# State-space norm in tiles 2 to 5: channel groups added on VectorE, two products instead of eight on TensorE

## The chip, the core and the metric

The kernel runs on one core of one Trainium2 chip: TensorE (PE in the rows), VectorE (DVE), ScalarE (ACT), GpSimd (POOL) and the DMA queues, which SyncE (SP) issues here. The metric is the device time of one execution in microseconds; the time of a kernel is the median over its runs.

## What is computed

The reference is one transformer layer on 16 x 64 tokens of width 512: a cross-attention block, a state-space block and a mixture-of-experts feed-forward block, each on the normalised input and added to it. The change lies in the last lines of the state-space block, for 1024 channels:

```python
y = y.reshape(b, L, D_INNER) * silu(z)
mu = y.mean(-1, keepdims=True)
var = ((y - mu) ** 2).mean(-1, keepdims=True)
y = (y - mu) * jax.lax.rsqrt(var + LN_EPS) * ln_g + ln_b
return y @ W_out
```

## The kernel before

All numbers are float32. The 1024 tokens are eight tiles of 128 (t = 0 to 7). In the state-space block channels lie on the partitions: a tile's `y[q]` is 128 partitions x 8 channel groups x 128 tokens (MC = 8). Each engine has its program written out by hand, in the `step` functions of `tensor`, `scalar`, `vector` and `gpsimd`, one call per tile, and it goes through it in that order; engines meet only at semaphores. Nothing reorders the work.

The loop over tiles is a software pipeline. In step t TensorE finishes tile t and works ahead for tiles t + 1 (pair products) and t + 2 (projections). Between these stand pieces of the shared expert of the feed-forward block, `shared(t, place)`, places 0 to 5: the down product of the unit before (L1276), then the up products of this one (L1294). ScalarE applies a silu to each unit (L1439), VectorE multiplies by the other half (L1695), and the next place's down product waits for that on `s_hs`. In tiles 2 to 5 places 1 to 5 all hold a unit (tile 4 place 0 too).

The part around the norm, in the order of step t:

- VectorE `gated` (L1666 to L1668) makes the gated y and raises `s_y`; then `states_wanted` (L1588), the first distance of the chunk work of tile t + 1 (L1624), the multiplication of place 3 (L1695), and `centred` (L1673), which subtracts the mean.
- TensorE, after the up products of place 3: `mean` (L1235), eight 128x128 products with a matrix of 1/1024 that add into one bank, so every partition gets each token's mean. Then `projection_x` for tile t + 2 (L1116), which waits for ScalarE's silu of the convolution (L1387, `s_xc`); place 4, with the time-step products (L1142) between; `output` (L1244 for y times W_out, then L1251, eight products of the squares with one column, for the variance); place 5 (L1276, L1294).
- ScalarE: `pair_weights` (L1429), an activation table load and `convolved` (L1387), place 3's silu (L1439), the copies of `projection_x`, `magnitudes` of tile t + 2 (L1404 and L1405, which wait for TensorE's L1142), and only then `squares` (L1464), which writes the squares of the centred y and raises `s_sq`; then place 4's silu.
- VectorE after `centred`: `inside_chunks` of tile t + 1 for distances 1 to 4. Each distance is a product (L1631), a weighted copy (L1637) and an add (L1638). Then place 4's multiplication (L1695), `output` (L1678 to L1561: the variance column, a root from GpSimd, the scaled result, the next norm, ending in `xf`), and place 5.

Of the kernel before, what the change touches and what calls it, by code (L numbers as in the profile page):

```python
# [20 lines left out]
ALU = mybir.AluOpType  # L21
# [3 lines left out]
P = 128  # L25
# [5 lines left out]
NT = N // P  # L31
# [6 lines left out]
MC = C // P  # L38
# [727 lines left out]
def state_space(nc, d, c, sb, sem, ps, xres, w_in_a, s_w_in, xf_d, xfp, logits, s_xf_d, s_zero_d, load_ahead, a):  # L766

    B_DT, B_CB, B_OUT, B_VAR, B_TR = 3, 3, 0, 1, 1
# [17 lines left out]
    FIRST_PAIRS = 5  # L786
# [36 lines left out]
    y = [sb(f"y{q}", [P, MC, P]) for q in range(2)]  # L823
# [4 lines left out]
    st = sb("st", [P, MC, NK * NS])  # L828
# [6 lines left out]
    hT = [sb(f"hT{q}", [P, PT]) for q in range(2)]  # L835

    sq = vT[:].rearrange("p (m t) -> p m t", m=MC)
    xfp = [xfp[0], sb("xfp1", [P, KD, PT]), xfp[1]]

    def xfT_tile(t):  # L840
# [64 lines left out]
    s_sT = sem("B_sT")  # L905
    s_y2 = sem("B_y2")
    s_y = sem("B_y")
    s_mean = sem("B_mean")
    s_yc = sem("B_yc")
    s_sq = sem("B_sq")  # L910
    s_vcol = sem("B_vcol")
    s_out = sem("B_out")
    s_xf = sem("B_xf")
# [13 lines left out]
    def flat(t):  # L927
        return t[:].rearrange("p m t -> p (m t)")

    def banks(a, b):  # L930
        return ps[:, a:b, :].rearrange("p b n -> p (b n)")
# [138 lines left out]
    def tensor(pe):  # L1070
# [160 lines left out]
        def mean(t, q):  # L1231

            pe.wait_ge(s_y, t + 1)
            for m in range(MC):
                mm = nc.tensor.matmul(ps[:, B_OUT, 0:P], c["ones_over_c"][:], y[q][:, m, :], start=(m == 0),  # L1235
                                      stop=(m == MC - 1))
            mm.then_inc(s_mean, 1)

        def output(t, q):

            pe.wait_ge(s_gain, MC)
            pe.wait_ge(s_yc, t + 1)
            for m in range(MC):
                mm = nc.tensor.matmul(ps[:, B_OUT, :], y[q][:, m, :], w_out[:, m, :], start=(m == 0), stop=(m == MC - 1))  # L1244
            mm.then_inc(s_out, 1)
            if t + 2 < NT:

                pe.wait_ge(s_pr, 6 * t + 18)
            pe.wait_ge(s_sq, t + 1)
            for m in range(MC):  # L1250
                mm = nc.tensor.matmul(ps[:, B_VAR, 0:1], sq[:, m, :], c["ones_over_c"][:, 0:1], start=(m == 0),  # L1251
                                      stop=(m == MC - 1))
            mm.then_inc(s_vcol, 1)

        def ffn_input_transposed(t):
# [42 lines left out]
        def step(t, q, more, more2):  # L1298
# [21 lines left out]

            shared(t, 3, half_the_pairs if more else None)
            mean(t, q)
            if more2:
                projection_x(t + 2, q)
# [192 lines left out]
    def vector(dve):  # L1517
# [15 lines left out]
        def chain(t, *instructions):  # L1533
            for ins in instructions:
                ins.then_inc(s_chain, 1)
            done["chain"] += len(instructions)
            dve.wait_ge(s_chain, OWN_C * t + done["chain"])

        def back(t, *instructions):
            for ins in instructions:  # L1540
                ins.then_inc(s_back, 1)
            done["back"] += len(instructions)
            dve.wait_ge(s_back, OWN_B * t + done["back"])

        def chunks(t):
            return t[:].rearrange("p m (k t) -> p (m k) t", t=Q)
# [3 lines left out]
        def statistics(n, t):  # L1550
            stand_alone(dve)
            nc.vector.bn_stats(bst[n][:], xres[:, t, :]).then_inc(s_bst, 1)
            bst_done[0] += 1
            dve.wait_ge(s_bst, bst_done[0])
            stand_alone(dve)
            nc.vector.bn_aggr(mv[n][:], bst[n][:]).then_inc(s_var[n], 1)

        def normalise(n, dst, t, s_out):
            dve.wait_ge(s_var[n], t + 1)
            dve.wait_ge(s_rstd[n], t + 1)  # L1560
            nc.vector.tensor_scalar(dst[:], xres[:, t, :], mv[n][:, 0:1], rstd[n][:], ALU.subtract,  # L1561
                                    ALU.mult).then_inc(s_out, 1)
# [29 lines left out]
        def softplus(t):  # L1592

            dve.wait_ge(s_pos, t + 1)
            dve.wait_ge(s_ln, t + 1)
            front(t, nc.vector.scalar_tensor_tensor(t0[:], t1[:], 1.0, t0[:], ALU.subtract, ALU.subtract),
                  nc.vector.tensor_tensor(dts[:], pos[:], dts[:], ALU.add))
            front(t, nc.vector.tensor_tensor(dts[:], dts[:], t0[:], ALU.subtract))
            assert done["front"] == OWN_F, done
# [10 lines left out]
        def inside_chunks(t, q, distances):  # L1610
            def weight(j):

                return cbw[:, j, :].rearrange("p (k t) -> p k t", t=Q).unsqueeze(1)[:, :, :, j:Q].to_broadcast(
                    [P, MC, NK, Q - j])

            def four(t, j):
                return t[:].rearrange("p m (k t) -> p m k t", t=Q)[:, :, :, j:Q]

            for j in distances:
                if j == 0:  # L1620
                    done["chain"] = 0
                    dve.wait_ge(s_v, 8 * t + 1)
                    dve.wait_ge(s_cbw, t + 1)
                    chain(t, nc.vector.tensor_tensor(four(y[q], 0), four(v[0], 0), weight(0), ALU.mult))  # L1624
                    dve.wait_ge(s_dec, 8 * t + 8)
                    continue
                new, old = v[j % 2], v[(j - 1) % 2]
                if j >= 2:

                    dve.wait_ge(s_vend, 8 * t + j - 1)  # L1630
                nc.vector.tensor_tensor(chunks(new)[:, :, j:Q], chunks(dec)[:, :, j:Q],  # L1631
                                        chunks(old)[:, :, j - 1:Q - 1], ALU.mult).then_inc(s_v, 1)
                dve.wait_ge(s_v, 8 * t + j + 1)
                if t == 0:

                    dve.wait_ge(a.s_f1_mm, NT)
                chain(t, nc.vector.tensor_tensor(four(tmp, j), four(new, j), weight(j), ALU.mult))  # L1637
                chain(t, nc.vector.tensor_tensor(chunks(y[q])[:, :, j:Q], chunks(y[q])[:, :, j:Q],  # L1638
                                                 chunks(tmp)[:, :, j:Q], ALU.add))
# [20 lines left out]
        def offset_added(t):  # L1660
            done["back"] = 0
            back(t, nc.vector.tensor_tensor(xres[:, t, :], xres[:, t, :], b_out[:], ALU.add))

        def gated(t, q):
            dve.wait_ge(s_y2, t + 1)
            back(t, nc.vector.tensor_tensor(flat(v[1]), flat(prod[q]), banks(0, 2), ALU.mult))  # L1666
            back(t, nc.vector.tensor_tensor(y[q][:], y[q][:], v[1][:], ALU.add))
            nc.vector.tensor_tensor(y[q][:], y[q][:], zs[q][:], ALU.mult).then_inc(s_y, 1)  # L1668

        def centred(t, q):  # L1670
            dve.wait_ge(s_mean, t + 1)
            dve.wait_ge(s_y, t + 1)
            nc.vector.tensor_tensor(y[q][:], y[q][:], ps[:, B_OUT, 0:P].unsqueeze(1).to_broadcast([P, MC, P]),  # L1673
                                    ALU.subtract).then_inc(s_yc, 1)
# [15 lines left out]
        def shared(t, place):  # L1690
            n = unit.get((t, place))
            if n is None:
                return
            dve.wait_ge(s_sl, n + 1)
            nc.vector.tensor_tensor(hT[n % 2][:], hT[n % 2][:], ps[:, B_UP, PT:2 * PT], ALU.mult).then_inc(s_hs, 1)  # L1695
            if n == UN:
                shared_added(0)
# [19 lines left out]
        def chunks_finished(t, q):  # L1717
            done["chain"] = 2 * FIRST_PAIRS - 1
            inside_chunks(t, q, range(FIRST_PAIRS, Q))
            skip(t, q)  # L1720

        def step(t, q, more, more2):
            if t > 0:
                chunks_finished(t, q)
            if more2:
                statistics(0, t + 2)
            offset_added(t)
            if more2:
                normalise(0, xms[t + 2], t + 2, s_xm)
            if more:  # L1730
                softplus(t + 1)
            shared(t, 0)
            states(t, q)
            if more:
                running_sums(t + 1, 1 - q)
            if more2:
                convolution(t + 2, q, [0])
            shared(t, 1)
            if more2:
                convolution(t + 2, q, [1, 2])  # L1740
            shared(t, 2)
            gated(t, q)
            if more:
                states_wanted(t + 1)
                inside_chunks(t + 1, 1 - q, [0])
            shared(t, 3)
            centred(t, q)
            if more:
                inside_chunks(t + 1, 1 - q, range(1, FIRST_PAIRS))
            shared(t, 4)  # L1750
            output(t)
            shared(t, 5)
# [878 lines left out]
```

## Time and profile before

| | us |
|---|---|
| median of 3 runs (1516.46 to 1516.93) | 1516.64 |
| the profiled execution | 1517.56 |
| its span, first to last instruction | 1515.8 |
| TensorE busy | 1433.6 (95%) |
| VectorE busy | 707.8 (47%) |
| ScalarE busy | 384.4 (25%) |

The profiled execution is 0.92 us above the median, and 1.76 us of its time lie outside the span. Shares of busy time mix stages with different limits; the state-space steps run from about 400 to 898 us, and a step of tiles 2 to 5 takes about 70 us. One product of float32 leaves two records in the trace, so eight products read x16. The ends of matmuls are modelled: for what a group of products takes, read from its start to the start of what follows.

### The profile page before, as it was taken

How to read it: one execution, taken by the hardware profiler on the slowest of the kernel's cores; microseconds unless marked ns; L12 is line 12 of the kernel's file. 1: busy time of each engine (PE TensorE's matmuls, PEld its weight loads, DVE VectorE, ACT ScalarE, POOL GpSimd, SP SyncE). 2: the span in 40 equal slices, each digit the busy share in tenths (PEclk: the TensorE clock that was granted, in tenths of full speed). 3: DMA queues.
4: the chain of work that ended last, by engine and by line, in shares of the span. 5: the costliest groups of instructions: out<-in, count | busy, mean ns of one | idle time of the engine just before them, and what ended most of it. 6: DMA issues, size and time to landing. Idle time of an engine off the chain costs nothing. (4 is left out here: it accounts for less than half of the span.)

```text
span 1515.8 us, 21042 instructions
## 1 busy us (share of the span) xinstructions
PE 1433.6 (95%) x8208; PEld 1075.9 (71%) x8208; DVE 707.8 (47%) x1454; ACT 384.4 (25%) x812; POOL 278.3 (18%) x379
## 2 busy tenths in 40 slices
PE   8899999997888999999989889999999999999998
PEld 4556666675776778777767668577877878878776
DVE  0245444549888877767776434611212112121124
ACT  1111122255455344344432111001111111111110
POOL 2011111214253242515223102230000000000003
PEclk9999999998698999999999999999999999999999
DMA  9633228300100122121232239646767677576635
GB/s 369 263 137 112 112 111 308 123 1 1 43 8 8 36 70 63 57 77 50 63 126 70 84 104 391 216 173 220 275 213 289 231 259 289 196 293 246 242 131 161
DMA packets 129889, 235.75 MB, mean 156 GB/s; under 512 B 8203, under 2 KB 40971, under 8 KB 125206
## 3 DMA queue, kind: packets, MB, share of 16 engines
q1 hardware_dynamic: 121846, 214.21, 39.5%
q0 software_dynamic: 4864, 15.21, 2.9%
q10 hardware_dynamic: 3104, 5.31, 0.9%
q8 instruction: 49, 0.80, 0.2%
q14 instruction: 26, 0.21, 0.0%
HBM read 217.34 MB, written 18.94 MB: 156 GB/s over the span
## 5 line engine op out<-in xcount | busy, mean ns | idle before, releaser
L2275 PEld LDWEIGHTS psC<-C_hTs,C_w 128*128 128x128 f32 x1536 | 209.3, 190 | 6.7 <-issue 6.7
L2275 PE MATMUL psC<-C_hTs,C_w 128*128 128x160 f32 x1536 | 212.1, 300 | 0.0
L2481 DVE TENSOR_TENSOR C_hTs<-C_sl,psC 128x160 f32<-128x160 f32 x128 | 41.1, 321 | 208.7 <-ACT C_sl L2351 208.7
L1094 PE MATMUL psAB<-arena,w_in_a 128*128 128x128 f32 x768 | 111.4, 283 | 6.1 <-ACT arena L1366 6.1
L2283 PE MATMUL psC<-C_w,C_hTs 128*128 128x512 f32 x256 | 114.1, 598 | 0.9 <-DVE C_hTs L2481 0.8
L1094 PEld LDWEIGHTS psAB<-arena,w_in_a 128*128 128x128 f32 x768 | 100.2, 198 | 9.6 <-ACT arena L1451 5.3
L2351 ACT ACTIVATE C_sl<-psC 128x160 f32<-128x160 f32 x128 | 38.8, 303 | 266.1 <-PE psC L2275 194.0
L2204 POOL DMA_INDIRECT C_gathered<-expert_rows,C_slot_i x16 | 16.7, 1046 | 477.5 <-DMA expert_rows<-C_gathered 472.9
L341 PEld LDWEIGHTS psAB<-arena 128*128 128x128 f32 x768 | 88.1, 192 | 14.1 <-issue 7.1
L341 PE MATMUL psAB<-arena 128*128 128x128 f32 x768 | 92.6, 278 | 2.1 <-ACT arena L522 1.5
L2283 PEld LDWEIGHTS psC<-C_w,C_hTs 128*128 128x128 f32 x256 | 47.3, 190 | 55.6 <-issue 54.6
L1040 POOL TENSOR_TENSOR arena<-arena,ones 128x128 f32<-128x128 f32 x64 | 59.6, 931 | 112.0 <-DVE arena L1631 112.0
L2486 DVE COPY C_gathered<-psC 32x512 f32<-32x512 f32 x16 | 10.9, 678 | 145.9 <-PE psC L2290 145.9
L2275 PEld LDWEIGHTS psC<-C_hTs,w_in_a 128*128 128x128 f32 x512 | 69.8, 190 | 6.8 <-issue 5.9
L2275 PE MATMUL psC<-C_hTs,w_in_a 128*128 128x160 f32 x512 | 71.7, 301 | 0.8 <-ACT C_hTs L2343 0.8
L1276 PE MATMUL psAB<-arena 128*128 128x512 f32 x128 | 64.7, 630 | 3.2 <-DVE arena L1695 2.4
L1037 POOL TENSOR_TENSOR arena<-arena 128x128 f32<-128x128 f32 x56 | 63.1, 1126 | 0.0
L522 ACT COPY arena<-psAB 128x512 f32<-128x512 f32 x56 | 31.6, 587 | 123.6 <-PE psAB L334 81.6
L1294 PE MATMUL psAB<-xfp,arena 128*128 128x256 f32 x256 | 60.1, 384 | 0.0
L1294 PE MATMUL psAB<-arena 128*128 128x256 f32 x256 | 59.2, 383 | 0.0
L1294 PEld LDWEIGHTS psAB<-arena 128*128 128x128 f32 x256 | 48.5, 191 | 13.4 <-issue 7.0
L1577 DVE SCALAR_TENSOR_TENSOR arena<-arena 128x128 f32<-128x128 f32 x192 | 55.7, 361 | 4.9 <-ACT arena L1379 4.5
(281 smaller groups left out, 2373.5 us busy)
## 6 DMA issues: line engine op xcount, KB each, us to landing
C_w<-in_ew SPq DMA_DIRECT2D x48, 1024.0 KB, 9.3
C_w<-in_ew SPq DMA_DIRECT2D x16, 2048.0 KB, 10.8
arena<-in_sw SPq DMA_DIRECT2D x96, 256.0 KB, 3.4
arena<-in_ctxT SPq DMA_DIRECT2D x16, 1024.0 KB, 7.0
arena<-in_ctx SPq DMA_DIRECT2D x16, 1024.0 KB, 6.8
w_in_a<-in_ew SPq DMA_DIRECT2D x16, 1024.0 KB, 7.1
C_w<-in_sw SPq DMA_DIRECT2D x8, 1024.0 KB, 16.2
C_w<-in_sw SPq DMA_DIRECT2D x3, 2048.0 KB, 13.6
```

The source lines that it names most:

```text
L341: mm = nc.tensor.matmul(ps[:, bank, m * P:(m + 1) * P], w[:, k, m * P:(m + 1) * P], src[:, k, :], start=(k == 0), stop=(k == KD - 1))
L522: nc.scalar.copy(flat(dst), ps[:, bank, :]).then_inc(s_out, 1)
L1037: nc.gpsimd.tensor_tensor(pch[:, :, j:j + 1], pch[:, :, j - 1:j], dch[:, :, j:j + 1], ALU.mult).then_inc(s_prod, 1)
L1040: nc.gpsimd.tensor_tensor(vend[:].rearrange("p m (k t) -> p (m k) t", t=Q)[:, :, Q - 1 - j:Q - j], v[j % 2][:].rearrange("p m (k t) -> p ( ...
L1094: mm = nc.tensor.matmul(ps[:, banks[j], a * P:(a + 1) * P], w_in[k][:, m * P:(m + 1) * P], xmT[:, k, :], start=(k == 0), stop=(k == KD - 1))
L1276: mm = nc.tensor.matmul(ps[:, B_DOWN + i, :], hT[n % 2][:, i * P:(i + 1) * P], w2r[n % 2][:], start=(n % UN == 0), stop=(n % UN == UN - 1))
L1294: mm = nc.tensor.matmul(ps[:, B_UP, a * PT:(a + 1) * PT], w13r[n % 2][:, a, k, :], xfp[n // UN][:, k, :], start=(k == 0), stop=(k == KD - 1))
L1577: ins = [nc.vector.scalar_tensor_tensor(out(m), xe[:, m, :, j:j + L], chan[:, m, j:j + 1], out(m), ALU.mult, ALU.add) for m in range(MC)]
L2275: mm = nc.tensor.matmul(ps[:, 2 + m % 3, a * CAP:(a + 1) * CAP], w_of(q, a, k, m), xsT[q][:, k, :], start=(k == 0), stop=(k == KD - 1))
L2283: mm = nc.tensor.matmul(ps[:, 5 + q, :], eT[q][:, m, 0:P], w2[q][:, m, :], start=(m == 0), stop=(m == MH - 1))
L2351: nc.scalar.activation(sl[m % 2][:, 0:CAP], ps[:, 2 + m % 3, 0:CAP], ACT.Silu).then_inc(s_esl, 1)
L2481: nc.vector.tensor_tensor(eT[q][:, m, :], sl[m % 2][:, 0:CAP], ps[:, 2 + m % 3, CAP:2 * CAP], ALU.mult).then_inc(s_e, 1)
```

## The change

For tiles 2 to 5 (`SUMMED`) VectorE adds the eight channel groups of the gated y to four and these to two, in `ysum`, and later does the same with the squares, in `sqsum`. Both results lie in parts of `st`, a buffer that is unused at that time of the step. TensorE's `mean` and the variance then need two products each; they wait for the sums (`s_ysum`, `s_sqsum`) besides what they waited for. The adds of y come right behind `gated`. The adds of the squares come behind distance 1 of `inside_chunks`, ahead of distances 2 to 4, and wait there for ScalarE's squares (`s_sq`). ScalarE's and GpSimd's programs stay as they are.

```diff
     hT = [sb(f"hT{q}", [P, PT]) for q in range(2)]
 
     sq = vT[:].rearrange("p (m t) -> p m t", m=MC)
+    SUMMED = range(2, NT - 2)
+    ysum, sqsum = st[:, 0:2, 0:P], st[:, 4:6, 0:P]
     xfp = [xfp[0], sb("xfp1", [P, KD, PT]), xfp[1]]
 
     def xfT_tile(t):
...
     s_sT = sem("B_sT")
     s_y2 = sem("B_y2")
     s_y = sem("B_y")
+    s_ysum = sem("B_ysum")
     s_mean = sem("B_mean")
     s_yc = sem("B_yc")
     s_sq = sem("B_sq")
+    s_sqsum = sem("B_sqsum")
     s_vcol = sem("B_vcol")
     s_out = sem("B_out")
     s_xf = sem("B_xf")
...
         def mean(t, q):
 
             pe.wait_ge(s_y, t + 1)
-            for m in range(MC):
-                mm = nc.tensor.matmul(ps[:, B_OUT, 0:P], c["ones_over_c"][:], y[q][:, m, :], start=(m == 0),
-                                      stop=(m == MC - 1))
+            of = y[q]
+            if t in SUMMED:
+                pe.wait_ge(s_ysum, 2 * SUMMED.index(t) + 2)
+                of = ysum
+            for m in range(of.shape[1]):
+                mm = nc.tensor.matmul(ps[:, B_OUT, 0:P], c["ones_over_c"][:], of[:, m, :], start=(m == 0),
+                                      stop=(m == of.shape[1] - 1))
             mm.then_inc(s_mean, 1)
 
         def output(t, q):
...
 
                 pe.wait_ge(s_pr, 6 * t + 18)
             pe.wait_ge(s_sq, t + 1)
-            for m in range(MC):
-                mm = nc.tensor.matmul(ps[:, B_VAR, 0:1], sq[:, m, :], c["ones_over_c"][:, 0:1], start=(m == 0),
-                                      stop=(m == MC - 1))
+            of = sq
+            if t in SUMMED:
+                pe.wait_ge(s_sqsum, 2 * SUMMED.index(t) + 2)
+                of = sqsum
+            for m in range(of.shape[1]):
+                mm = nc.tensor.matmul(ps[:, B_VAR, 0:1], of[:, m, :], c["ones_over_c"][:, 0:1], start=(m == 0),
+                                      stop=(m == of.shape[1] - 1))
             mm.then_inc(s_vcol, 1)
 
         def ffn_input_transposed(t):
...
             back(t, nc.vector.tensor_tensor(flat(v[1]), flat(prod[q]), banks(0, 2), ALU.mult))
             back(t, nc.vector.tensor_tensor(y[q][:], y[q][:], v[1][:], ALU.add))
             nc.vector.tensor_tensor(y[q][:], y[q][:], zs[q][:], ALU.mult).then_inc(s_y, 1)
+            if t in SUMMED:
+                dve.wait_ge(s_y, t + 1)
+                groups_summed(t, st[:, 0:4, 0:P], y[q], s_ysum)
+
+        def groups_summed(t, room, of, s_sum):
+            n = 2 * SUMMED.index(t)
+            nc.vector.tensor_tensor(room, of[:, 0:4, :], of[:, 4:8, :], ALU.add).then_inc(s_sum, 1)
+            dve.wait_ge(s_sum, n + 1)
+            nc.vector.tensor_tensor(room[:, 0:2, :], room[:, 0:2, :], room[:, 2:4, :], ALU.add).then_inc(s_sum, 1)
+
+        def squares_summed(t):
+            if t in SUMMED:
+                dve.wait_ge(s_sq, t + 1)
+                groups_summed(t, st[:, 4:8, 0:P], sq, s_sqsum)
 
         def centred(t, q):
             dve.wait_ge(s_mean, t + 1)
...
             shared(t, 3)
             centred(t, q)
             if more:
-                inside_chunks(t + 1, 1 - q, range(1, FIRST_PAIRS))
+                inside_chunks(t + 1, 1 - q, [1])
+            squares_summed(t)
+            if more:
+                inside_chunks(t + 1, 1 - q, range(2, FIRST_PAIRS))
             shared(t, 4)
             output(t)
             shared(t, 5)
```

VectorE in step 2, from the gated y to the multiplication of place 4 (L1695 before, L1721 after). Before (L1631, L1637 and L1638 are one distance of the chunk work; x7 and x6 are its shrinking width):

```order
L1668 TENSOR_TENSOR arena<-arena 128x1024 [waits B_dve_back]
L1588 TENSOR_TENSOR B_cd<-psAB,next_chunk 128x128 [waits B_cr_mm]
L1624 TENSOR_TENSOR arena<-arena 128x1024 [waits B_cbw,B_v]
L1695 TENSOR_TENSOR arena<-arena,psAB 128x256 [waits B_shared_silu,B_dec,B_dve_chain]
L1673 TENSOR_TENSOR arena<-arena,psAB 128x1024 [waits B_y,B_mean]
L1631 TENSOR_TENSOR arena<-arena 128x128x7
L1637 TENSOR_TENSOR arena<-arena 128x128x7 [waits B_v]
L1638 TENSOR_TENSOR arena<-arena 128x128x7 [waits B_dve_chain]
L1631 TENSOR_TENSOR arena<-arena 128x128x6 [waits B_vend,B_dve_chain]
L1637 TENSOR_TENSOR arena<-arena 128x128x6 [waits B_v]
```

After:

```order
L1680 TENSOR_TENSOR arena<-arena 128x1024 [waits B_dve_back]
L1687 TENSOR_TENSOR arena<-arena 128x4x128 [waits B_y]
L1689 TENSOR_TENSOR arena<-arena 128x2x128 [waits B_ysum]
L1600 TENSOR_TENSOR B_cd<-psAB,next_chunk 128x128 [waits B_cr_mm]
L1636 TENSOR_TENSOR arena<-arena 128x1024 [waits B_cbw,B_v]
L1721 TENSOR_TENSOR arena<-arena,psAB 128x256 [waits B_shared_silu,B_dec,B_dve_chain]
L1699 TENSOR_TENSOR arena<-arena,psAB 128x1024 [waits B_y,B_mean]
L1643 TENSOR_TENSOR arena<-arena 128x128x7
L1649 TENSOR_TENSOR arena<-arena 128x128x7 [waits B_v]
L1650 TENSOR_TENSOR arena<-arena 128x128x7 [waits B_dve_chain]
L1687 TENSOR_TENSOR arena<-arena 128x4x128 [waits B_sq,B_dve_chain]
L1689 TENSOR_TENSOR arena<-arena 128x2x128 [waits B_sqsum]
```

Two adds (L1687, L1689) now stand between L1680 and L1600, and two more, the first with a wait for `B_sq`, between distance 1 and distance 2; distances 2 to 4 and the multiplication of place 4 stand behind that wait.

TensorE in step 2, from the mean to the start of place 5 (L1276 there is the down product that waits for place 4's multiplication, `B_shared_h`). Before:

```order
L1235 MATMUL psAB<-arena,ones_over_c 128x128 [waits B_y]
L1235 MATMUL psAB<-arena,ones_over_c 128x128 x7
L1116 MATMUL psAB<-arena 96x128 [waits B_bd,B_cd,B_weights,B_xc]
L1116 MATMUL psAB<-arena 96x128 x7
L1244 MATMUL psAB<-arena 128x512 [waits B_yc,B_gain]
L1244 MATMUL psAB<-arena 128x512 x7
L1251 MATMUL psAB<-ones_over_c,arena 128x1 [waits B_sq,B_pr]
L1251 MATMUL psAB<-ones_over_c,arena 128x1 x7
L1276 MATMUL psAB<-arena 128x512 [waits B_w2r1,B_shared_h]
L1276 MATMUL psAB<-arena 128x512
```

After:

```order
L1243 MATMUL psAB<-arena,ones_over_c 128x128 [waits B_ysum,B_y]
L1243 MATMUL psAB<-arena,ones_over_c 128x128
L1120 MATMUL psAB<-arena 96x128 [waits B_bd,B_cd,B_weights,B_xc]
L1120 MATMUL psAB<-arena 96x128 x7
L1252 MATMUL psAB<-arena 128x512 [waits B_yc,B_gain]
L1252 MATMUL psAB<-arena 128x512 x7
L1263 MATMUL psAB<-ones_over_c,arena 128x1 [waits B_sqsum,B_sq,B_pr]
L1263 MATMUL psAB<-ones_over_c,arena 128x1
L1288 MATMUL psAB<-arena 128x512 [waits B_w2r1,B_shared_h]
L1288 MATMUL psAB<-arena 128x512
```

The mean and the variance are two products each, with one wait more each; nothing else changed its place.

## Rows read from the trace of the kernel before

**Rows 1.** The page, busy time of each engine, share of the span, instructions.

```profile
PE 1433.6 (95%) x8208; PEld 1075.9 (71%) x8208; DVE 707.8 (47%) x1454; ACT 384.4 (25%) x812; POOL 278.3 (18%) x379
```

**Rows 2.** Stretch: length, busy us of PE, PEld, DVE, ACT, POOL (counts), PE clock, DMA, GB/s.

```profile
570.00:640.00 70.00, 68.18 (x414) 54.15 (x413) 52.85 (x92) 29.82 (x56) 24.25 (x28) 1.00 0.20 61
```

**Rows 3.** TensorE's timeline, step 3: start, us, instruction [idle before <- releaser].

```profile
601.84 1.95 PE L1235 MATMUL psAB<-arena,ones_over_c 128*128 128x128 f32 x16
603.63 1.92 PE L1116 MATMUL psAB<-arena 128*96 128x128 f32 x16
...
610.70 0.71 PE L1142 MATMUL psAB<-arena 17*128 17x128 f32 x8
...
613.17 7.03 PE L1244 MATMUL psAB<-arena 128*128 128x512 f32 x16
620.04 1.84 PE L1251 MATMUL psAB<-ones_over_c,arena 128*128 128x1 f32 x16
621.74 1.96 PE L1276 MATMUL psAB<-arena 128*128 128x512 f32 x4
623.54 3.62 PE L1294 MATMUL psAB<-xfp,arena 128*128 128x256 f32 x16
```

**Rows 4.** ScalarE's timeline, the same step.

```profile
600.13 1.01 ACT L1429 COPY arena<-psAB 128x1024 f32<-128x1024 f32 x1 [4.58 <-PE psAB L1168]
...
602.45 1.06 ACT L1387 ACTIVATE arena<-arena 128x1024 f32<-128x1024 f32 x1
...
611.46 1.02 ACT L1404 ACTIVATE arena<-psAB 128x1024 f32<-128x1024 f32 x1 [4.02 <-PE psAB L1142]
...
613.28 1.06 ACT L1464 ACTIVATE arena<-arena 128x1024 f32<-128x1024 f32 x1
```

**Rows 5.** VectorE's timeline, the same step.

```profile
597.62 1.56 DVE L1668 TENSOR_TENSOR arena<-arena 128x1024 f32<-128x1024 f32 x1
...
601.25 1.23 DVE L1624 TENSOR_TENSOR arena<-arena 128x1024 f32<-128x1024 f32 x1 [1.86 <-ACT arena L1429]
...
607.63 1.23 DVE L1638 TENSOR_TENSOR arena<-arena 128x896 f32<-128x896 f32 x1
608.90 1.29 DVE L1631 TENSOR_TENSOR arena<-arena 128x768 f32<-128x768 f32 x1
610.22 0.96 DVE L1637 TENSOR_TENSOR arena<-arena 128x768 f32<-128x768 f32 x1
...
616.49 0.69 DVE L1637 TENSOR_TENSOR arena<-arena 128x512 f32<-128x512 f32 x1
617.22 0.84 DVE L1638 TENSOR_TENSOR arena<-arena 128x512 f32<-128x512 f32 x1
618.09 0.42 DVE L1695 TENSOR_TENSOR arena<-arena,psAB 128x256 f32<-128x256 f32 x1
621.92 0.16 DVE L1678 COPY B_mv<-psAB 128x1 f32<-128x1 f32 x1 [3.41 <-PE psAB L1251]
...
627.95 0.55 DVE L1631 TENSOR_TENSOR arena<-arena 128x384 f32<-128x384 f32 x1
```

**Rows 6.** VectorE's timeline, an operation on 256 elements a partition.

```profile
574.38 0.42 DVE L1655 TENSOR_TENSOR arena<-arena 128x256 f32<-128x256 f32 x1
```

**Rows 7.** TensorE's timeline, steps 6 and 7, products behind a wait.

```profile
790.43 1.97 PE L1217 MATMUL psAB<-ident,arena 128*128 128x128 f32 x16 [1.82 <-DVE arena L1655]
...
826.33 3.47 PE L1276 MATMUL psAB<-arena 128*128 128x512 f32 x4 [0.63 <-DVE arena L1695]
...
839.63 1.94 PE L1183 MATMUL psAB<-ident,arena 128*128 128x128 f32 x8 [3.98 <-POOL arena L1040]
```

**Rows 8.** Stretches of steps 6 and 7, columns as in rows 2.

```profile
826.30:829.60 3.30, 3.27 (x5) 1.30 (x6) 1.68 (x4) 0.00 (x0) 0.99 (x4) 0.56 0.00 0
839.60:841.40 1.80, 1.77 (x9) 1.80 (x10) 1.76 (x8) 0.59 (x1) 0.00 (x0) 0.50 0.04 9
841.40:844.30 2.90, 2.90 (x6) 1.19 (x6) 1.25 (x4) 0.58 (x1) 0.00 (x0) 0.59 0.00 0
```

## The prediction

> **What bounds the kernel now.** I read the page's busy times first: TensorE is busy 95% of the span, no other engine over half [rows 1]. An average says little of one stage, so I then read the busy time of a stretch of 70 us about as long as one step of tiles 2 to 5: TensorE 68.18 us, VectorE 52.85, at full clock (1.00 is 2.4 GHz) [rows 2]. TensorE sets the length of these steps, and VectorE has some 17 us of slack in each. That makes the change look right: it moves work from the bound engine to one with room. But slack in sum is not slack at the place where the work is put, so I then read three timelines of one step (tile 3) side by side: TensorE [rows 3], ScalarE [rows 4] and VectorE [rows 5]. Steps 2, 4 and 5 show the same rows at the same distances, so each term counts four times.
>
> **The mean's products.** Sixteen records (eight products) run from 601.84 to 603.63 [rows 3], 0.112 us each; twelve go, 1.34 us. What stands behind them is L1116, and it waits for the silu of the convolution, `s_xc`. ScalarE ends that (L1387) at 602.45 + 1.06 = 603.51 [rows 4]; L1116 starts at 603.63, 0.12 us later. So before the change two things were late together. ScalarE's chain comes from L1429, released at 600.13 by TensorE's pair products [rows 4], ahead of the mean, and the change does not touch it. L1116 can come forward by about 0.1 us at most; the other 1.2 us turn into a wait of TensorE. Gain: 0.1 us a step, not 1.34.
>
> **The adds of y.** No row shows a contiguous add of 512 elements from two operands; the nearest are 0.69 us (L1637) and 0.84 (L1638, an add with a broken pattern), each with 0.04 to the next start [rows 5]; for 256 elements it is 0.42 [rows 6]. Two dependent adds cost 0.69 + 0.04 + 0.42 + 0.04 = 1.19 us, at most 1.34. I take 1.19, as the operands are nearly contiguous. They start when L1668 ends, 597.62 + 1.56 = 599.18, and end by 600.5. VectorE waits 1.86 us for ScalarE's L1429 right there, until 601.25 [rows 5], which hides them; L1588, queued behind them, takes its place in that wait. TensorE comes to the mean at 601.84, so the sums are in time by 1.3 us. Cost: nothing; without that cover it would be the 1.19.
>
> **The variance's products.** Sixteen records from 620.04 to 621.74 [rows 3], 0.106 us each; twelve go, 1.28 us.
>
> **The adds of the squares.** Here the place decides. On VectorE they stand behind distance 1 of the chunk work, which ends at 607.63 + 1.23 = 608.86 [rows 5]. They wait for ScalarE's squares. ScalarE has these behind L1404, which TensorE's L1142 releases at 611.46, and ends them at 613.28 + 1.06 = 614.34 [rows 4]; with the 0.1 us from above, 614.24. Before the change nobody minded, since only the variance at 620.04 needed them. Now VectorE stands still from 608.9 until about 614.35 (0.11 us for the handoff, as from L1429's end at 601.14 to L1624 at 601.25), 5.4 us, and then adds for 1.19. Distance 2 starts at 615.54 instead of 608.90, 6.6 us late. One thing comes back: distance 2's first product took 1.29 us where L1637 took 0.96 for the same 768 elements [rows 5]. If that excess comes from work beside it, it is gone after the wait, so I take 6.4, with ends 6.3 (all of the 0.33 back) and 6.8 (none, and the adds at 1.34).
>
> What is queued behind: distances 2 to 4 and place 4's multiplication L1695, which ends at 618.09 + 0.42 = 618.51 now [rows 5] and at 624.9 then. TensorE's first instruction of place 5, L1276, waits for it. TensorE is through with the variance at 620.04 - 0.1 + 0.42 = 620.4, so it waits 4.5 us and starts at about 624.9 instead of 621.74: **3.2 us later a step**, ends 3.1 and 3.6. Both gains of TensorE vanish in that wait. The rest of the step follows TensorE: VectorE's `output` (L1678, 621.92 before, after a wait of 3.41 us for the variance) starts 3.0 us later, less than TensorE's shift, and place 5's multiplication waits for ScalarE, that for TensorE's L1294. No later wait of TensorE on VectorE gets shorter by it, so nothing gives the 3.2 us back, and the next step starts the same pattern anew.
>
> The Trainium skill's "TensorE: Matmul & The Clock Gate", section "Architectural detail: the array is 16× 32×32, not 1× 128×128", says that ScalarE and VectorE are strict first-in, first-out. That speaks against this change: VectorE cannot do distance 2 while it waits. The trace agrees: it idles 3.41 us before L1678 although the chunk work of distance 5 (627.95), which needs nothing of TensorE, stands a few instructions behind [rows 5]. If it did not hold, the step would cost only the adds' 1.2 us, which is the fast case below.
>
> **TensorE's clock.** A wait of 4.5 us behind half a microsecond of one-column products is new in these steps. What followed such places: in step 6 the same L1276, 0.63 us late behind the one-column products, ran at a granted 0.56 in its 3.3 us and took from 826.33 to 829.60, 3.27 us, against 1.80 (621.74 to 623.54) [rows 3, 7, 8]: 1.5 us lost. After a wait of 3.98 us the clock was 0.50 for 1.8 us and 0.59 for the next 2.9 [rows 7, 8], a loss of 0.9 + 1.2 = 2.1 us. After a wait of 1.82 us nothing was lost (L1217 in 1.97 us for sixteen records at 790.43, the pace of the mean's 1.95). The new wait is longer than all of these. I take 1.7 us a step, with ends 0 and 2.1. The wait of 1.2 us at L1116 is like that of 1.82, and I take nothing for it.
>
> **Sum.** 4 x (3.2 + 1.7) = 19.6 us. The profiled execution took 1517.56 us, its span 1515.8; with the change about 1537.2. Against the median of 1516.64, 0.92 lower, the forecast is **1536.2 us**. Steps 0, 1, 6 and 7 and the feed-forward block are shifted whole.
>
> **Rivals.**
>
> *The clock holds.* TensorE's clock doesn't fall in the new wait, or in few steps. For it: the row at 790.43. Against: that wait was less than half as long. 4 x 3.2 = 12.8 us, 1529.4.
>
> *The first wait costs clock too.* If the 1.2 us at L1116 also halve the clock, 1.7 us are lost ahead of L1142, which releases ScalarE's L1404, so the squares and all behind them are later by the same: 4 x (3.2 + 1.7 + 1.7) = 26.4, 1543.0. Against it: the same row at 790.43, and that TensorE is dense ahead of it.
>
> *Faster: VectorE's wait for the squares does not bind.* If they are there when distance 1 ends, VectorE loses only 1.19 us, place 4's multiplication ends at 619.7, ahead of the 620.4 at which TensorE gets to L1276, and the step gains 0.1 + 1.28 = 1.38 us: 4 x 1.38 = 5.5, 1511.1. It decides at 0.7 us (620.4 less 619.7): the squares would have to be there by 609.6, and they end at 614.3. ScalarE's order is unchanged, so this needs a ScalarE that runs elsewhere than the rows show. If the mean's products paid in full as well, it would be 4 x 2.62 = 10.5, 1506.2.
>
> *No change.* A partial cover, the squares some 2 us after 609.6, would cancel gain and loss: 1516.6. No row speaks for it.
>
> **How the numbers follow.** A difference under 0.2% (3 us) can hardly be told from no change here. Forecast, stall and clock loss: 0.62. Clock holds: 0.18. First wait costs clock too: 0.10. Faster: 0.06. No change: 0.04. So slower 0.90, same 0.04, faster 0.06. The range reaches from a stall with clock loss in hardly a step, 4 x 3.1 = 12.4 less a little for a term of the squares that I may have too high, to the case above the forecast: 1527 to 1544. Left out are the faster and the same cases and the tails.
>
> **What the profile after would show.** If I am right: in steps 2 to 5 the adds of the squares on VectorE with 5 to 5.5 us of idle time before each first one, released by ScalarE's squares; the adds of y without a wait of TensorE for them; 1.2 us of idle TensorE before `projection_x`, released by ScalarE's silu; 4 to 5 us before place 5's down product, released by VectorE; a granted clock of 0.5 to 0.6 in the 3 us behind that; VectorE's wait before L1678's copy gone; the distance from one step's mean to the next longer by 4 to 6 us; the other steps as long as before. I am wrong if squares are ready at distance 1's end, if place 5 does not wait for VectorE, or if the steps are shorter than before.

## The result and the profile after

| | before | after |
|---|---|---|
| median, us | 1516.56 | 1538.54 (1537.16 to 1539.35) |
| ratio | | 1.0141, 95% interval 1.0128 to 1.0153 |
| profiled execution's span, us | 1515.8 | 1537.0 |

The changed kernel is slower by 22.0 us, 1.4%. (The ratios here and below are the recorded ones; the quotient of the two medians differs from them by up to 0.0005.) The forecast was 1536.2 in a range of 1527 to 1544. On the page of after, the first row answers to [rows 1]. The second is a group of TensorE's products: busy time and mean ns of one, then the idle time of TensorE just before them.

```profile
PE 1432.2 (93%) x8112; PEld 1069.2 (70%) x8112; DVE 714.7 (47%) x1470; ACT 384.5 (25%) x812; POOL 278.2 (18%) x379
...
L1288 PE MATMUL psAB<-arena 128*128 128x512 f32 x128 | 70.3, 677 | 20.4 <-DVE arena L1721 19.5
```

TensorE has 96 records fewer than before (8112 against 8208 [rows 1]), so the removed products are gone. By the prices of the prediction they were worth 4 x (1.34 + 1.28) = 10.5 us, yet TensorE is busy only 1.4 us less: what is left takes some 9 us longer. And the span is 21.2 us longer. The group is the down products of the shared expert (L1276 before, L1288 now): 19.5 us of idle time, released by VectorE's multiplication L1721, 4 x 4.29 us in steps 2 to 5 (the wait is the same in each), the rest in step 6, which had it before.

TensorE's timeline of step 3 (start, us, instruction, idle time before and its releaser), to be read beside [rows 3]:

```profile
607.35 0.61 PE L1243 MATMUL psAB<-arena,ones_over_c 128*128 128x128 f32 x4
609.07 1.99 PE L1120 MATMUL psAB<-arena 128*96 128x128 f32 x16 [1.11 <-ACT arena L1399]
...
616.21 0.71 PE L1146 MATMUL psAB<-arena 17*128 17x128 f32 x8
...
618.68 7.03 PE L1252 MATMUL psAB<-arena 128*128 128x512 f32 x16
625.55 0.50 PE L1263 MATMUL psAB<-ones_over_c,arena 128*128 128x1 f32 x4
630.33 3.78 PE L1288 MATMUL psAB<-arena 128*128 128x512 f32 x4 [4.29 <-DVE arena L1721]
633.91 4.44 PE L1306 MATMUL psAB<-xfp,arena 128*128 128x256 f32 x16
```

The mean takes 4 records and TensorE then waits 1.11 us for ScalarE's silu (L1399, L1387 before). The variance takes 4 records, and then there is a wait of 4.29 us for place 4's multiplication. From the start of the mean to the start of place 5 it is 22.98 us, 19.90 before (621.74 less 601.84 in [rows 3]): 3.08 us more. L1288 then takes 3.58 us to the next start, where it took 1.80.

ScalarE in the same step, beside [rows 4]: the silu of the convolution, the first of `magnitudes`, the squares.

```profile
607.96 1.06 ACT L1399 ACTIVATE arena<-arena 128x1024 f32<-128x1024 f32 x1
...
616.97 1.02 ACT L1416 ACTIVATE arena<-psAB 128x1024 f32<-128x1024 f32 x1 [4.02 <-PE psAB L1146]
...
618.79 1.06 ACT L1476 ACTIVATE arena<-arena 128x1024 f32<-128x1024 f32 x1
```

The squares end at 618.79 + 1.06 = 619.85; the order is what it was. VectorE in the same step, beside [rows 5]: the adds of y, the first work of the next tile, the end of distance 1, the adds of the squares, distance 2, place 4's multiplication, the variance's copy.

```profile
604.73 0.69 DVE L1687 TENSOR_TENSOR arena<-arena 128x512 f32<-128x512 f32 x1
605.45 0.42 DVE L1689 TENSOR_TENSOR arena<-arena 128x256 f32<-128x256 f32 x1
...
606.75 1.23 DVE L1636 TENSOR_TENSOR arena<-arena 128x1024 f32<-128x1024 f32 x1 [0.68 <-ACT arena L1441]
...
613.14 1.24 DVE L1650 TENSOR_TENSOR arena<-arena 128x896 f32<-128x896 f32 x1
619.95 0.69 DVE L1687 TENSOR_TENSOR arena<-arena 128x512 f32<-128x512 f32 x1 [5.57 <-ACT arena L1476]
620.67 0.42 DVE L1689 TENSOR_TENSOR arena<-arena 128x256 f32<-128x256 f32 x1
621.02 0.95 DVE L1643 TENSOR_TENSOR arena<-arena 128x768 f32<-128x768 f32 x1
...
629.86 0.42 DVE L1721 TENSOR_TENSOR arena<-arena,psAB 128x256 f32<-128x256 f32 x1
630.20 0.15 DVE L1704 COPY B_mv<-psAB 128x1 f32<-128x1 f32 x1
```

Behind distance 1 VectorE stands still for 5.57 us, until the squares are there. The adds of y (604.73, 605.45) lie in the wait for L1441 that was 1.86 us in [rows 5] and is 0.68 now. L1704, the variance's copy, follows L1721 with no wait: VectorE is now the late one where it waited 3.41 us for the variance before.

TensorE's granted clock, in the column before the last two (columns as in [rows 2]): behind the wait of 1.11 us in step 3, in the first 8 us of place 5 of that step, and in the same down products of step 6.

```profile
609.00:611.40 2.40, 1.99 (x16) 1.77 (x16) 1.98 (x3) 0.57 (x4) 0.00 (x0) 1.00 0.88 261
630.30:633.90 3.60, 3.57 (x4) 1.51 (x5) 1.67 (x4) 0.00 (x0) 0.94 (x4) 0.50 0.01 2
633.90:638.30 4.40, 4.40 (x19) 3.74 (x18) 0.75 (x1) 0.00 (x0) 1.15 (x2) 0.81 0.15 60
847.60:849.40 1.80, 1.79 (x4) 0.87 (x5) 0.77 (x2) 0.00 (x0) 0.74 (x2) 1.00 0.00 0
```

In step 3 the clock is 1.00 behind the first wait. In place 5 it is 0.50 of full speed (1.2 GHz) for 3.6 us and 0.81 on average over the next 4.4. In step 6, which the change leaves alone, it is 1.00; before the change it was 0.56 there [rows 8].

From mean to mean steps 2 to 5 are 21.23 us longer together (the table below), which is the longer span; what else moved (step 6 shorter by 1.2, what follows step 7's mean longer by 1.2) cancels.

### The profile page after: what moved, and what is told of

Read it like the earlier page. It is cut to its first block and busy times, and to the rows that moved or that the text cites. A ratio compares the mean times of both kernels' runs of the same rounds, so it can differ in the third digit from the quotient of the medians.

```text
span 1537.0 us, 20870 instructions
## 1 busy us (share of the span) xinstructions
PE 1432.2 (93%) x8112; PEld 1069.2 (70%) x8112; DVE 714.7 (47%) x1470; ACT 384.5 (25%) x812; POOL 278.2 (18%) x379
## 5 line engine op out<-in xcount | busy, mean ns | idle before, releaser
L1288 PE MATMUL psAB<-arena 128*128 128x512 f32 x128 | 70.3, 677 | 20.4 <-DVE arena L1721 19.5
L1041 POOL TENSOR_TENSOR arena<-arena 128x128 f32<-128x128 f32 x56 | 63.1, 1126 | 0.0
L1306 PEld LDWEIGHTS psAB<-xfp,arena 128*128 128x128 f32 x256 | 49.5, 197 | 13.4 <-issue 6.0
```

The costliest lines, as they stand in the source:

```text
L1041: nc.gpsimd.tensor_tensor(pch[:, :, j:j + 1], pch[:, :, j - 1:j], dch[:, :, j:j + 1], ALU.mult).then_inc(s_prod, 1)
L1288: mm = nc.tensor.matmul(ps[:, B_DOWN + i, :], hT[n % 2][:, i * P:(i + 1) * P], w2r[n % 2][:], start=(n % UN == 0), stop=(n % UN == UN - 1))
L1306: mm = nc.tensor.matmul(ps[:, B_UP, a * PT:(a + 1) * PT], w13r[n % 2][:, a, k, :], xfp[n // UN][:, k, :], start=(k == 0), stop=(k == KD - 1))
```

## The experiments

The kernel before was run again beside each set: 1517.42 us beside the first four kernels, 1517.69 beside the last four. Ratios are to those runs. The step lengths are a finer measure, as they leave out what varies elsewhere between executions.

The distance from the start of one step's mean to the start of the next, in us, read from the TensorE timelines (the first row of the mean in each step):

| kernel | 2 to 3 | 3 to 4 | 4 to 5 | 5 to 6 | sum of the four | 6 to 7 |
|---|---|---|---|---|---|---|
| before | 69.18 | 73.99 | 69.97 | 64.24 | 277.38 | 62.31 |
| after | 74.65 | 79.67 | 74.76 | 69.53 | 298.61 | 61.08 |
| e1_wait_only | 74.13 | 77.71 | 73.71 | 69.06 | 294.61 | 62.24 |
| e2_y_only | 69.18 | 73.99 | 69.96 | 64.24 | 277.37 | 62.38 |
| e3_adds_later | 67.85 | 72.64 | 68.63 | 62.89 | 272.01 | 60.48 |
| e4_squares_early | 67.85 | 72.64 | 68.62 | 62.92 | 272.03 | 60.51 |
| e5_keep_busy | 72.32 | 77.12 | 73.09 | 67.37 | 289.90 | 60.34 |
| e6_silu_early_all | 66.49 | 71.30 | 67.27 | 61.55 | 266.61 | 62.61 |
| e7_silu_early_alone | 69.18 | 73.97 | 69.96 | 64.23 | 277.34 | 62.18 |
| e8_squares_only | 74.50 | 79.59 | 74.77 | 69.48 | 298.34 | 61.08 |

**The wait alone.** Is it the wait for the squares, or the adds and the short products? The kernel before, plus the wait:

```diff
-                inside_chunks(t + 1, 1 - q, range(1, FIRST_PAIRS))
+                inside_chunks(t + 1, 1 - q, [1])
+            if t in range(2, NT - 2):
+                dve.wait_ge(s_sq, t + 1)
+            if more:
+                inside_chunks(t + 1, 1 - q, range(2, FIRST_PAIRS))
```

> The kernel before plus one line: in steps 2 to 5 VectorE waits for ScalarE's squares behind distance 1, and nothing is added there; all products of TensorE stay. If the wait is the cause: VectorE stands still 5.5 us a step, distance 2 starts 5.2 to 5.5 us late, place 4's multiplication ends at about 623.7 in the times of step 3, TensorE has done its eight variance products at 621.7 and waits 2.0 us; with 0 to 2.3 us of clock loss behind that wait 4 x 2.0 to 4 x 4.3 us, 1525 to 1534 us. If instead the adds themselves (VectorE's time, or the short runs of products on TensorE) made the change slower, this kernel takes 1516.6.

Measured: 1534.48 us, ratio 1.011 (1.0095 to 1.0126), 17.1 us slower than before. VectorE's timeline of step 3, the end of distance 1 and the start of distance 2:

```profile
612.54 1.24 DVE L1638 TENSOR_TENSOR arena<-arena 128x896 f32<-128x896 f32 x1
619.35 0.96 DVE L1631 TENSOR_TENSOR arena<-arena 128x768 f32<-128x768 f32 x1 [5.57 <-ACT arena L1464]
```

And TensorE's, the variance and place 5:

```profile
624.96 1.84 PE L1251 MATMUL psAB<-ones_over_c,arena 128*128 128x1 f32 x16
628.67 3.67 PE L1276 MATMUL psAB<-arena 128*128 128x512 f32 x4 [1.88 <-DVE arena L1695]
632.18 3.62 PE L1294 MATMUL psAB<-xfp,arena 128*128 128x256 f32 x16
```

The granted clock of these down products:

```profile
628.60:632.20 3.60, 3.53 (x5) 1.53 (x6) 1.71 (x5) 0.00 (x0) 1.25 (x4) 0.53 0.00 0
```

One wait that adds no work costs 17 us, most of what the change costs. VectorE idles the same 5.57 us; TensorE waits 1.88 us, since it has all eight variance products to do, and the down products take 3.51 us to the next start at a clock of 0.53. From the mean to place 5 it is 21.91 us (606.76 in this run to 628.67), 2.01 more than before. So of the 17.2 us that the four steps are longer, some 8.1 are the later start and the other 9.1 the slower clock, 2.3 a step. What the change costs beyond this, 4.0 us in the four steps, is about what the adds take on VectorE: 1.07 us a step, from 619.95 to 621.02. The time lies 0.5 us above the range expected, which was counted from a kernel before 0.8 us faster than the one beside these runs.

**The first half alone.** The mean with two products, the squares as before (the wait, the adds of the squares and the short variance taken out of the change):

```diff
-            squares_summed(t)
             if more:
...
             of = sq
-            if t in SUMMED:
-                pe.wait_ge(s_sqsum, 2 * SUMMED.index(t) + 2)
-                of = sqsum
```

> Only the first half of the change: the groups of the gated y are added on VectorE and the mean is two products; the squares are as before. If L1116 is held by ScalarE's silu of the convolution, the 1.34 us of products a step turn into a wait of 1.1 to 1.2 us ahead of it and the time is 1516.2 (same). Rival, the mean's products were what TensorE waited on: 4 x 1.34 less, 1511.2.

Measured: 1517.33 us, ratio 1.000 (0.9991 to 1.001). TensorE's timeline of step 3, the mean and `projection_x`:

```profile
600.01 0.61 PE L1243 MATMUL psAB<-arena,ones_over_c 128*128 128x128 f32 x4
601.73 1.99 PE L1120 MATMUL psAB<-arena 128*96 128x128 f32 x16 [1.11 <-ACT arena L1396]
```

The four steps take 277.37 us against 277.38. The products are gone and the wait for the silu takes their place to the last tenth; the adds of y cost nothing.

**The second half alone.** The mean's eight products, the squares as in the change:

```diff
             of = y[q]
-            if t in SUMMED:
-                pe.wait_ge(s_ysum, 2 * SUMMED.index(t) + 2)
-                of = ysum
...
-            if t in SUMMED:
-                dve.wait_ge(s_y, t + 1)
-                groups_summed(t, st[:, 0:4, 0:P], y[q], s_ysum)
```

> Only the second half of the change: the mean's eight products stay, the squares are added on VectorE behind distance 1 and the variance is two products. If the loss is all in this half: as the whole change, 1537 to 1539 (the mean's products only fill the time that is a wait otherwise). Rival, the two halves add up: 1543 or more, or under 1533.

Measured: 1537.87 us, ratio 1.0135 (1.012 to 1.0151): the whole change's loss (298.34 us in the four steps against 298.61). TensorE's timeline of step 3: the mean, `projection_x` without a wait, and place 5 behind the same 4.29 us.

```profile
607.09 1.95 PE L1240 MATMUL psAB<-arena,ones_over_c 128*128 128x128 f32 x16
608.87 1.93 PE L1120 MATMUL psAB<-arena 128*96 128x128 f32 x16
...
630.08 3.78 PE L1285 MATMUL psAB<-arena 128*128 128x512 f32 x4 [4.29 <-DVE arena L1715]
```

**The adds of the squares, later.** The change, with one call moved:

```diff
-                inside_chunks(t + 1, 1 - q, [1])
+                inside_chunks(t + 1, 1 - q, range(1, 4))
             squares_summed(t)
             if more:
-                inside_chunks(t + 1, 1 - q, range(2, FIRST_PAIRS))
+                inside_chunks(t + 1, 1 - q, range(4, FIRST_PAIRS))
```

> The change, with the adds of the squares behind distance 3 instead of distance 1. If only the place made it slower: the squares are there (614.3 in the times of step 3) when distance 3 ends (615.4), VectorE doesn't wait, place 4's multiplication ends at 619.7, TensorE gets to place 5 at 620.4 and doesn't wait; each step gains 1.28 + 0.1 us, 1511.1. Rival, the adds cost time wherever they are: 1516 or more.

Measured: 1512.27 us, ratio 0.9965 (0.9953 to 0.9977). VectorE's timeline of step 3: the end of distance 3, the adds of the squares, distance 4's first product, place 4's multiplication; then TensorE's, the variance and place 5.

```profile
614.23 0.97 DVE L1650 TENSOR_TENSOR arena<-arena 128x640 f32<-128x640 f32 x1
615.24 1.01 DVE L1687 TENSOR_TENSOR arena<-arena 128x512 f32<-128x512 f32 x1
616.28 0.42 DVE L1689 TENSOR_TENSOR arena<-arena 128x256 f32<-128x256 f32 x1
616.62 0.69 DVE L1643 TENSOR_TENSOR arena<-arena 128x512 f32<-128x512 f32 x1
...
618.94 0.42 DVE L1721 TENSOR_TENSOR arena<-arena,psAB 128x256 f32<-128x256 f32 x1
```

```profile
619.83 0.50 PE L1263 MATMUL psAB<-ones_over_c,arena 128*128 128x1 f32 x4
620.20 1.96 PE L1288 MATMUL psAB<-arena 128*128 128x512 f32 x4
```

No wait on either engine: the multiplication ends at 619.36, TensorE comes to place 5 at 620.20. The four steps take 5.37 us less than before, where the forecast for this case was 5.5.

**The squares, earlier.** The change with VectorE as it is, and one call of ScalarE moved:

```diff
                 projection_x(t + 2)
-                magnitudes(t + 2)
             squares(t, q)
+            if more2:
+                magnitudes(t + 2)
```

> The change with VectorE as it is, but ScalarE makes the squares ahead of magnitudes instead of behind, in all steps. If the wait for ScalarE's order is the cause: the squares end at about 608.6 (in the times of step 3) when distance 1 ends at 608.9, VectorE loses only the adds' 1.2 us, 1511.1 as with the adds later. Rival, the place on VectorE is wrong by itself: over 1520.

Measured: 1511.46 us, ratio 0.9965 (0.9953 to 0.9978), the four steps as in the kernel with the adds later (272.03 us and 272.01). ScalarE's timeline of step 3 (the squares, the first of `magnitudes`) and VectorE's (the end of distance 1, the first add of the squares):

```profile
605.36 1.06 ACT L1476 ACTIVATE arena<-arena 128x1024 f32<-128x1024 f32 x1
609.48 1.02 ACT L1416 ACTIVATE arena<-psAB 128x1024 f32<-128x1024 f32 x1 [3.06 <-PE psAB L1146]
```

```profile
605.65 1.24 DVE L1651 TENSOR_TENSOR arena<-arena 128x896 f32<-128x896 f32 x1
606.93 1.02 DVE L1688 TENSOR_TENSOR arena<-arena 128x512 f32<-128x512 f32 x1
```

The squares end at 606.42 and the add starts at 606.93, right behind distance 1. ScalarE's time for them lies in a wait of `magnitudes` for TensorE that was 4.0 us and is 3.06 now. So the place on VectorE was not wrong by itself: it was wrong for this ScalarE order.

**TensorE kept busy in the wait.** The change, plus four products whose result nothing uses:

```diff
+            if t in SUMMED:
+                pe.wait_ge(s_bt, t + 3)
+                pe.wait_ge(s_cd, t + 2)
+                for m in range(4):
+                    nc.tensor.matmul(ps[:, B_XZ[2], :], y[q][:, m, :], w_out[:, m, :], start=(m == 0), stop=(m == 3))
             shared(t, 5)
```

> The change, with four more 128x512 products on TensorE behind the variance in steps 2 to 5 (about 3.4 us of its wait of 4.3), into a bank that is overwritten afterwards; their result is used by nothing. If 2.2 us a step of the loss are the clock that falls in the wait: the wait's end doesn't move, place 5 runs at 1.00 and the time falls by about 4 x 2.2 to 1529.7 although TensorE does more. Rival, the place-5 products are slow for another reason: 1538 or more.

Measured: 1529.22 us, ratio 1.0079 (1.0065 to 1.0093): 9.3 us faster than the change, with 16 products more. TensorE's timeline of step 3: the variance, the added products (L1343), place 5.

```profile
623.14 0.50 PE L1263 MATMUL psAB<-ones_over_c,arena 128*128 128x1 f32 x4
623.51 3.68 PE L1343 MATMUL psAB<-arena 128*128 128x512 f32 x8
627.96 1.98 PE L1288 MATMUL psAB<-arena 128*128 128x512 f32 x4 [0.77 <-DVE arena L1726]
629.78 3.62 PE L1306 MATMUL psAB<-xfp,arena 128*128 128x256 f32 x16
```

The granted clock in place 5:

```profile
627.90:633.40 5.50, 5.44 (x22) 4.07 (x23) 2.46 (x6) 0.00 (x0) 2.09 (x5) 1.00 0.01 4
```

From the mean (604.95 in this run) to place 5 it is 23.01 us, as in the change: the stall hasn't moved. But the clock stays at 1.00, the down products take 1.82 us and the up products follow at full pace. So the clock is what the four steps win, 298.61 less 289.90 = 8.7 us; the rest of the 9.3 lies outside them (step 6 is 0.7 us shorter than in the change). What is left, 12.5 us in the four steps, is the stall.

**The silu of the convolution, earlier.** With the adds behind distance 3, and in the kernel before alone:

```diff
                 decays(t + 1)
-                pair_weights(t + 1)
             if more2:
                 convolved(t + 2, q)
+            if more:
+                pair_weights(t + 1)
```

> The change with the adds of the squares behind distance 3, and ScalarE's silu of the convolution moved ahead of pair_weights, so that it is done before TensorE gets to the mean. If the mean's products are lost to that silu alone, L1120 starts right behind the two products and another 4 x 1.1 us go: 1506.5 to 1507.5, faster than before by 0.6%. Rival, something else stands right behind (the wait for the copies, place 4's multiplication): 1511.

Measured: 1508.34 us, ratio 0.994 (0.9926 to 0.9953). ScalarE's timeline of step 2 (the silu, `pair_weights`) and TensorE's (the mean, `projection_x`):

```profile
527.67 1.06 ACT L1399 ACTIVATE arena<-arena 128x1024 f32<-128x1024 f32 x1
530.94 1.01 ACT L1441 COPY arena<-psAB 128x1024 f32<-128x1024 f32 x1 [2.21 <-PE psAB L1172]
```

```profile
532.65 0.61 PE L1243 MATMUL psAB<-arena,ones_over_c 128*128 128x128 f32 x4
533.10 1.91 PE L1120 MATMUL psAB<-arena 128*96 128x128 f32 x16
```

The silu is done at 528.73 and `projection_x` follows the mean's four records without a wait. The four steps lose another 5.40 us, 1.35 each, which is the whole price of twelve records of the mean (1.34). In the times it is 9.35 us less than before against 5.15 with the adds later, 4.2 more; in this profile step 6 was 2.1 us longer than in that one (below). This version beats both kernels, by 0.6% and 2.0%.

> The kernel before with only ScalarE's silu of the convolution moved ahead of pair_weights. TensorE reached L1116 when the silu ended to within 0.1 us, so nothing is won alone: 1516 to 1517, same. Rival, the earlier silu is worth something without the sums: 1512.

Measured: 1517.1 us, ratio 0.9995 (0.9986 to 1.0004), the four steps as before to 0.04 us. The earlier silu is worth nothing alone: it pays only once the mean is shorter.

## Why the prediction was right, step by step

- *The mean's products*: right. The forecast was 0.1 us won and a wait of 1.2; the wait is 1.11 us, and e2_y_only shows no gain. Not even the 0.1 us reached what stands behind: the squares end 12.50 us after the mean's start before and after (601.84 to 614.34, 607.35 to 619.85), where I had them 0.1 earlier. e6_silu_early_all shows that the silu was all that held them.
- *The adds of y*: right, 0.69 and 0.42 us, hidden in the wait for ScalarE, and free in e2_y_only.
- *The adds of the squares*: the place, the wait and its length were right (5.4 us forecast, 5.57 measured, the 0.1 us from above being most of the difference; place 4's multiplication and a wait of TensorE of 4.5, measured 4.29). The 0.33 us that I had expected back in distance 2's first product came back in full: 1.29 in [rows 5], 0.95 at 621.02. I had counted three quarters of it, so the term was 3.2 us a step and measured 3.08, just under its lower end of 3.1.
- *TensorE's clock*: right in kind, too small in size. I took 1.7 us a step. From the starts, step 3 lost 1.78 in the down products (3.58 against 1.80) and 0.8 more behind them; over the four steps it is 21.23 - 4 x 3.08 = 8.9 us, 2.2 a step, above the end of 2.1 that I had allowed for. e5_keep_busy, where the clock holds, gives it as 8.7. The row I took it from, step 6 of before, had a wait of 0.63 us and 3.3 us at 0.56; here the clock was at 0.50 for 3.6 us and not back at once. What I argued from the waits' lengths does not hold: I set the row at 790.43 aside because its wait of 1.82 us was less than half as long, but in e1_wait_only a wait of 1.88 us cost 2.3 us a step, as much as the one of 4.29.
- *The sum*: 19.6 us forecast; less 0.5 for the stall and 2.1 more for the clock it is 21.2, which is what the span grew by. The two errors went opposite ways. The medians differ by 22.0, so 0.8 us are between executions.
- *The rivals*: that the clock holds (1529.4) is what e5_keep_busy made true on purpose, at 1529.22; 12.5 us in the four steps against the rival's 12.8 bear it out, while that the two times agree to 0.2 us is partly luck, as the kernel before ran 1.1 us slower beside that run and its step 6 was 2.0 us shorter. The faster case, 1511.1 if VectorE's wait does not bind, came true in e3_adds_later and e4_squares_early (1512.27 and 1511.46, each 0.35% under before), the second without touching VectorE. That the 1.2 us at L1116 (L1120 now) cost clock too: no, the granted clock behind that wait is 1.00, and from `projection_x`'s start to that of the next product (L1125 at 611.40, L1121 at 605.90 before) it is 2.33 us behind the wait and was 2.27 without it.

On the clock the Trainium skill's "TensorE: Matmul & The Clock Gate", section "Part 1: The HAM clock gate (the "warmup" mystery)", says that the throttled state is the default and that activity releases it. The runs agree with that: with useless products in the wait the clock in place 5 was 1.00 instead of 0.50, and the kernel was faster by 9 us.

## What to carry to other kernels

Work moved off the bound engine must be placed by when its inputs are there, not by where the other engine has idle time in sum: here one wait put in front of work that the bound engine needs cost more than the products saved. Before counting a saving, read what the next instruction on the bound engine waits for; here that ended within about a tenth of a microsecond, so the saving turned into a wait, and the other chain had to move first. And a new wait on TensorE can cost twice: here the wait made place 5 start 3.1 us later, and the lower clock behind it cost another 2.2; the wait of 1.11 us ahead of `projection_x` cost no clock.

## What had not been expected of the hardware

The clock does not go by the length of the wait alone. In e1_wait_only a wait of 1.88 us behind 1.7 us of one-column products was followed by 3.51 us for the down products (1.80 at full clock), while before the change L1217 ran at full pace behind a wait of 1.82 us [rows 7]. And in step 6 the same wait of 0.63 to 0.64 us behind the same one-column products was followed by a slow stretch in some kernels' profiles (before, 3.27 us) and not in others (after, 1.82 us), which moves that step by 1.2 to 2.1 us. What decides it there was not tried.

In e3_adds_later the first add of the squares took 1.01 us where those of y take 0.69, and distance 4's first product behind it 0.69 where it took 1.01 before the change: the excess of a third of a microsecond belongs to the place behind a distance, not to the instruction. In the changed kernel, after 5.57 us of waiting, it was not there. That GpSimd's work at that time is the reason fits, but was only argued: as that add began in e3_adds_later, GpSimd was still at its L1041 (614.47 to 615.70), which in the changed kernel had ended at 614.88, 5 us ahead of the add. But L1637 at 616.49 [rows 5] took its 0.69 us beside GpSimd's L1040 (616.53 to 617.51), so running beside GpSimd is not enough by itself.
